# A factorisation loop over two images: image 1 moved half an iteration behind image 0, with other semaphores and tiles for the sums

### What does this kernel compute?

```python
def nnmf_conv(x, w):                       # 6 groups of channels, 3x3 windows
    wp = jnp.abs(w)
    wp = wp / jnp.maximum(wp.sum(axis=(1, 2, 3), keepdims=True), EPS)
    wt = transpose_kernel(wp, HEADS)
    x = x / jnp.maximum(x.sum(axis=1, keepdims=True), EPS)
    h = jnp.full((x.shape[0], cout, x.shape[2], x.shape[3]), 1.0 / cout, x.dtype)
    def step(h, _):
        recon = conv2d(h, wt, HEADS)
        nu = x / jnp.maximum(recon, EPS)
        h = h * conv2d(nu, wp, HEADS)
        h = h / jnp.maximum(h.sum(axis=1, keepdims=True), EPS)
        return (h, None)
    h, _ = lax.scan(step, h, None, length=25)
    return h
```

### Which lines change?

VectorE, ScalarE and TensorE get a new order of the same stages: image 1 runs about half an iteration behind image 0, and its last half iteration comes after the loop. The parts "two" and "four" change places for image 0. On TensorE the waits are on the constant 1, and the first product behind a wait takes 1 off the semaphore. `newton_product` and `seed_ratio` count on one semaphore (`tu`) in place of two, and `ratio` waits once. `factor_sums` makes two products of 64 output channels for each chunk in place of four of 32.

```diff
--- before.py
+++ after.py
@@ -263,7 +263,7 @@
             f_c f_y f_pool g_mm g_cmb g_log g_lgs f_s
             h_c h_sq h_var h_ln h_rs h_g h_xm h_put h_s1 h_s1r h_nx h_init rec0 r0
             j_back j_z2 j_c j_sq j_var j_ln j_rs j_yn j_zb k_bias k_bf k_fold k_f1 k_g k_f2 k_out""".split()
-        names += [f"{n}{j}" for j in range(IMGS) for n in """rec_four rec_two ln_four ln_two y_four y_two t_four t_two u_four u_two
+        names += [f"{n}{j}" for j in range(IMGS) for n in """rec_four rec_two ln_four ln_two y_four y_two tu_four tu_two
             nu_four nu_two cv_four cv_two hp_four hp_two hsum lns hrec hn_four hn_two""".split()]
         S = {n: ctx.enter_context(nc.semaphore(n)) for n in names}
         block = ctx.enter_context(nc.Block())
@@ -485,13 +485,15 @@
                 act.wait_ge(S[f"lns{j}"], i + 1)
                 nc.scalar.activation(sums[j], sums[j], ACT.Exp, scale=-1.0).then_inc(S[f"hrec{j}"], 1)
 
-            for i in range(ITERS):
-                if i:
-                    for part in range(2):
-                        for j in range(IMGS):
-                            seed(i, j, part)
-                for j in range(IMGS):
-                    inverse_sums(i, j)
+            inverse_sums(0, 0)
+            for i in range(1, ITERS):
+                seed(i, 0, 1)
+                seed(i, 0, 0)
+                inverse_sums(i - 1, 1)
+                seed(i, 1, 0)
+                inverse_sums(i, 0)
+                seed(i, 1, 1)
+            inverse_sums(ITERS - 1, 1)
 
 
             def centred_square(h):
@@ -779,24 +781,19 @@
                 chunks, tag = tagged(j, part)
                 dve.wait_ge(S["y_" + tag], i)
                 nc.vector.scalar_tensor_tensor(out=rt[:, j, chunks], in0=recon_of(j, chunks), scalar=TINY, in1=ry[:, j, chunks],
-                                               op0=ALU.add, op1=ALU.mult).then_inc(S["t_" + tag], 1)
+                                               op0=ALU.add, op1=ALU.mult).then_inc(S["tu_" + tag], 1)
 
             def seed_ratio(i, j, part):
                 chunks, tag = tagged(j, part)
+                dve.wait_ge(S["y_" + tag], i)
                 nc.vector.scalar_tensor_tensor(out=ru[:, j, chunks], in0=ry[:, j, chunks], scalar=INV_EPS, in1=nx[:, j, chunks],
-                                               op0=ALU.min, op1=ALU.mult).then_inc(S["u_" + tag], 1)
+                                               op0=ALU.min, op1=ALU.mult).then_inc(S["tu_" + tag], 1)
 
             def ratio(i, j, part):
                 chunks, tag = tagged(j, part)
-                dve.wait_ge(S["t_" + tag], i)
-                dve.wait_ge(S["u_" + tag], i)
+                dve.wait_ge(S["tu_" + tag], 2 * i)
                 nc.vector.scalar_tensor_tensor(out=nf[:, j, chunks], in0=rt[:, j, chunks], scalar=2.0, in1=ru[:, j, chunks],
                                                op0=ALU.subtract, op1=ALU.mult).then_inc(S["nu_" + tag], 1)
-
-            def quotient(i, j, part):
-                newton_product(i, j, part)
-                seed_ratio(i, j, part)
-                ratio(i, j, part)
 
             def update(i, j, part):
 
@@ -814,22 +811,41 @@
 
             for j in range(IMGS):
                 normalised_input(j)
-            for j in range(IMGS):
-                placed_input(j)
-                for part in range(2):
-                    first_ratio(j, part)
-
-            for i in range(ITERS):
-                if i:
-                    for part in range(2):
-                        for j in range(IMGS):
-                            quotient(i, j, part)
-                for part in range(2):
-                    for j in range(IMGS):
-                        update(i, j, part)
-                for j in range(IMGS):
-                    normalise(i, j, 0)
-                    normalise(i, j, 1)
+            placed_input(0)
+            first_ratio(0, 1)
+            first_ratio(0, 0)
+            placed_input(1)
+            update(0, 0, 0)
+            update(0, 0, 1)
+            first_ratio(1, 0)
+            normalise(0, 0, 1)
+            normalise(0, 0, 0)
+            first_ratio(1, 1)
+            for i in range(1, ITERS):
+                newton_product(i, 0, 1)
+                seed_ratio(i, 0, 1)
+                newton_product(i, 0, 0)
+                update(i - 1, 1, 0)
+                update(i - 1, 1, 1)
+                ratio(i, 0, 1)
+                seed_ratio(i, 0, 0)
+                ratio(i, 0, 0)
+                normalise(i - 1, 1, 0)
+                normalise(i - 1, 1, 1)
+                update(i, 0, 0)
+                update(i, 0, 1)
+                newton_product(i, 1, 0)
+                normalise(i, 0, 1)
+                seed_ratio(i, 1, 0)
+                normalise(i, 0, 0)
+                ratio(i, 1, 0)
+                seed_ratio(i, 1, 1)
+                newton_product(i, 1, 1)
+                ratio(i, 1, 1)
+            update(ITERS - 1, 1, 0)
+            update(ITERS - 1, 1, 1)
+            normalise(ITERS - 1, 1, 0)
+            normalise(ITERS - 1, 1, 1)
 
             for j in range(IMGS):
                 dve.wait_ge(S["j_back"], j + 1)
@@ -993,41 +1009,46 @@
                 mm.then_inc(S["d_f2"], 1)
 
 
-            def reconstruction(j, part):
+            def reconstruction(j, part, taken=None):
 
                 for n, (dy, dx) in enumerate(NEAR):
-                    for g in PART_GROUPS[part]:
+                    for k, g in enumerate(PART_GROUPS[part]):
                         (c, h), (q, to) = FACTOR_PLACE[g], RATIO_PLACE[g]
                         rows, out = half_parts(h), image[j][half_parts(to), q, 0:OCOL]
                         mm = nc.tensor.matmul(outer(out, dy, dx), band[rows, 1, c, n], square(hf[rows, j, c]), start=(n == 0),
                                               stop=(n == len(NEAR) - 1), skip_group_check=True)
+                        if taken and n == k == 0:
+                            mm.then_inc(S[taken], -1)
                 return mm
 
-            def reconstruct(i, j, part):
+            def reconstruct(j, part):
                 tag = ("four", "two")[part] + str(j)
-                pe.wait_ge(S["hn_" + tag], i)
-                reconstruction(j, part).then_inc(S["rec_" + tag], 1)
-
-            def correlate(i, j, part):
+                pe.wait_ge(S["hn_" + tag], 1)
+                reconstruction(j, part, "hn_" + tag).then_inc(S["rec_" + tag], 1)
+
+            def correlate(j, part):
 
                 tag = ("four", "two")[part] + str(j)
-                pe.wait_ge(S["nu_" + tag], i + 1)
+                pe.wait_ge(S["nu_" + tag], 1)
                 for n, (dy, dx) in enumerate(NEAR):
-                    for g in PART_GROUPS[part]:
+                    for k, g in enumerate(PART_GROUPS[part]):
                         (c, to), (q, h) = FACTOR_PLACE[g], RATIO_PLACE[g]
                         rows, out = half_parts(h), image[j][half_parts(to), c, 0:BCOL]
                         mm = nc.tensor.matmul(square(out), band[rows, 0, q, n], outer(nf[rows, j, q], dy, dx), start=(n == 0),
                                               stop=(n == len(NEAR) - 1), skip_group_check=True)
+                        if n == k == 0:
+                            mm.then_inc(S["nu_" + tag], -1)
                 mm.then_inc(S["cv_" + tag], 1)
 
-            def factor_sums(i, j, part):
-
-                pe.wait_ge(S["hp_" + ("four", "two")[part] + str(j)], i + 1)
+            def factor_sums(j, part):
+
+                tag = ("four", "two")[part] + str(j)
+                pe.wait_ge(S["hp_" + tag], 1)
                 for c in range(PARTS[part].start, PARTS[part].stop):
-                    for quarter in range(4):
-                        rows = slice(quarter * PCH, quarter * PCH + PCH)
-                        ones = slot_ones[:, quarter % 2 * PCH:quarter % 2 * PCH + PCH]
-                        mm = nc.tensor.matmul(sums[j][rows], ones, hf[:, j, c], start=(c == 0), stop=(c == PAIRS - 1))
+                    for half in range(2):
+                        mm = nc.tensor.matmul(sums[j][half_parts(half)], slot_ones, hf[:, j, c], start=(c == 0), stop=(c == PAIRS - 1))
+                        if half == 0 and c == PARTS[part].start:
+                            mm.then_inc(S["hp_" + tag], -1)
                 if part:
                     mm.then_inc(S[f"hsum{j}"], 1)
 
@@ -1093,23 +1114,32 @@
             put_input(0)
             put_input(1)
             keep_busy(6, 7)
-            for i in range(ITERS):
-                if i:
-                    for part in range(2):
-                        for j in range(IMGS):
-                            reconstruct(i, j, part)
-                for part in range(2):
-                    for j in range(IMGS):
-                        correlate(i, j, part)
-                for j in range(IMGS):
-                    factor_sums(i, j, 0)
-                    factor_sums(i, j, 1)
-
+            def last_half_of_image_1():
```

(24 more changed lines are left out.)

### What did one profiled run look like?

One profiled execution on the slowest core, in us unless ns is written; L12 is line 12 of the kernel. 1 busy time (PEld: TensorE's weight loads), 2 busy tenths in 40 slices (PEclk: granted clock), 3 DMA queues, 4 the chain that ended last, 5 costly groups with the idle time before them and its releaser, 6 DMA issues.

```text
span 241.5 us, 14232 instructions; the slowest of 8 cores (235.6 to 241.5 us)
## 1 busy us (share of the span) xinstructions
PE 201.5 (83%) x6534; PEld 167.2 (69%) x6534; DVE 144.1 (60%) x606; ACT 99.3 (41%) x359; POOL 11.3 (5%) x23
## 2 busy tenths in 40 slices
PE   7799999988778888887787788788788788898795
PEld 4457689677667677776676677677676677776473
DVE  1978773384565666665665666666655566676321
ACT  3485831614233444432434443243444334344371
POOL 4424200000000000000000000000000000000000
PEclk9979999999999999999999999999999999999959
DMA  6900000000000000000000000000000000000001
GB/s 137 293 12 1 3 1 3 0 3 5 3 5 7 3 5 5 3 5 4 5 4 5 5 3 5 7 3 5 3 5 5 4 7 5 3 5 5 4 0 33
DMA packets 1532, 3.76 MB, mean 16 GB/s; under 512 B 288, under 2 KB 800, under 8 KB 1472
## 3 DMA queue, kind: packets, MB, share of 16 engines
q1 hardware_dynamic: 1472, 2.85, 4.3%
HBM read 2.65 MB, written 0.20 MB: 12 GB/s over the span
## 4 chain that ended last, share of the span: by engine, by line
PE 56%; DVE 22%; ACT 12%; issue 6%; DMA 2%; DVEq 0%; SPq 0%
PE image L1019 20%; PE image L1002 10%; DVE nf L793 6%; PE sums L1030 5%; DVE rt L781 5%; DVE ru L786 5%; ACT ry L480 3%; DVE hf L812 3%; ACT ry L478 3%; PE sums L857 3%; ACT sums L486 2%; ACT sums L484 2%; PE image L1051 2%; DMA wqkv<-in_wqkv 2%; PE image L1128 1%
## 5 line engine op out<-in xcount | busy, mean ns | idle before, releaser
L1019 PE MATMUL image<-nf,band 64*64 64x64 f32 x2400 | 67.1, 224 | 14.8 <-DVE nf L793 11.7
L1019 PEld LDWEIGHTS image<-nf,band 64*64 64x64 f32 x2400 | 55.6, 134 | 25.5 <-DVE nf L793 17.6
L1002 PE MATMUL image<-hf,band 64*64 64x64 f32 x2352 | 55.3, 221 | 16.4 <-DVE hf L812 12.5
L1002 PEld LDWEIGHTS image<-hf,band 64*64 64x64 f32 x2352 | 50.1, 134 | 21.9 <-DVE hf L812 16.6
L484 ACT ACTIVATE sums<-sums 128x64 f32<-128x64 f32 x50 | 10.3, 207 | 81.4 <-PE sums L1030 81.2
L781 DVE SCALAR_TENSOR_TENSOR rt<-image,ry 128x162 f32<-128x162 f32 (+1 forms) x96 | 26.8, 280 | 26.0 <-ACT ry L480 26.0
L478 ACT ACTIVATE ry<-image 128x162 f32<-128x162 f32 (+1 forms) x96 | 25.1, 261 | 22.7 <-PE image L1002 22.5
L793 DVE SCALAR_TENSOR_TENSOR nf<-rt,ru 128x162 f32<-128x162 f32 (+1 forms) x96 | 27.5, 286 | 11.1 <-DVE ru L786 1.4
L812 DVE SCALAR_TENSOR_TENSOR hf<-sums,hf 128x128 f32<-128x128 f32 x100 | 19.6, 252 | 19.7 <-ACT sums L486 19.5
L480 ACT ACTIVATE ry<-ry 128x162 f32<-128x162 f32 (+1 forms) x96 | 29.3, 305 | 3.0
L805 DVE SCALAR_TENSOR_TENSOR hf<-image,hf 128x128 f32<-128x128 f32 (+1 forms) x100 | 21.7, 251 | 8.3 <-PE image L1019 8.0
(11 more groups left out here) (181 smaller groups left out, 162.5 us busy)
## 6 DMA issues: line engine op xcount, KB each, us to landing
band<-in_band SPq DMA_DIRECT2D x1, 768.0 KB, 8.2
con<-in_con SPq DMA_DIRECT2D x1, 456.0 KB, 5.6
w<-in_w SPq DMA_DIRECT2D x1, 336.0 KB, 6.8
w<-in_w SPq DMA_DIRECT2D x1, 288.0 KB, 6.4
xw<-in_xw SPq DMA_DIRECT2D x1, 192.0 KB, 2.7
x<-in_x SPq DMA_DIRECT2D x1, 192.0 KB, 5.8
out<-out_t SPq DMA_DIRECT2D x2, 96.0 KB, 1.7
vec<-in_vec SPq DMA_DIRECT2D x1, 160.5 KB, 2.6
```

Source lines behind the costliest of these rows:

```text
L1002: mm = nc.tensor.matmul(outer(out, dy, dx), band[rows, 1, c, n], square(hf[rows, j, c]), start=(n == 0), stop=(n == len(NEAR) - 1), skip_g ...
L1019: mm = nc.tensor.matmul(square(out), band[rows, 0, q, n], outer(nf[rows, j, q], dy, dx), start=(n == 0), stop=(n == len(NEAR) - 1), skip_g ...
```

### How long did it take before?

| | |
|---|---|
| time, median of 3 runs | 242.41 us (240.82 to 242.76) |
| profiled execution, its own time | 243.24 us |
| its span on the slowest core (235.6 to 241.5 us over the cores) | 241.5 us |
| TensorE products, busy | 201.5 us (83%), 6534 instructions |
| VectorE, busy | 144.1 us (60%), 606 instructions |
| ScalarE, busy | 99.3 us (41%), 359 instructions |
| chain of waits, by engine | TensorE 56%, VectorE 22%, ScalarE 12%, issue 6% |
| instruction queue | 51 transfers, 0.84 MB |

### Faster or slower?

Change in run time: +3.7%.

The changed kernel took 251.27 us (median of 4 runs, 249.38 to 252.91) beside 242.58 us before: a ratio of 1.037, 95% interval 1.028 to 1.046. It is slower. The profiled execution's slowest core spans 249.6 us.

What follows compares the result with a forecast made beforehand. The loop was taken as bound by dependences, with TensorE close behind. Gains of 0.35 + 0.2 + 0.03 = 0.58 us over 24 iterations, 14 us, less about 3 us at the end, net 11 us: 231.4 us, range 222 to 240.

Steps and rivals of the forecast that it cites:

- I give nothing for them: TensorE's "issue" pieces in the loop, such as 0.69 us: should shrink a little with 48 fewer instructions, counted as no gain.
- The idle behind VectorE comes back in part: TensorE's idle in the loop, 1.3 us an iteration: 0.3 to 0.4 us comes back by the half-iteration offset between images.
- the 11 us forecast: Whole kernel: net gain, from 14 us over 24 iterations less about 3 us for image 1's last half iteration.
- The shared semaphore's 0.03 us: In the loop: sharing one semaphore removes a wait of about 0.03 us an iteration.
- Larger sums shorten their piece by 0.2 us an iteration: TensorE's sums, 24 to 12 instructions an image: half the time over the fixed tail goes, some 0.2 us an iteration.
- The serial chain across the images: Loop: each half iteration chains correlation, update, ratio, correlation, 7.2 us an iteration; 249 us with drain; slower given 0.09.
- The 3 us for the last half iteration of image 1: After the loop: image 1's last half iteration runs almost alone and gives back about 3 us of the gain.

### Why was the prediction wrong?

The forecast was 231.4 us, 222 to 240; the kernel took 251.27 us, slower where faster was forecast. The main cause: the product behind each of TensorE's waits now also takes 1 off the semaphore, and its wait becomes an instruction of its own, 296 in all. TensorE's instructions come in blocks of 256, and with these waits among them the next block arrives late: TensorE stands still at the ends of blocks for about 27 us a core, after 8.1 us before. With counts that grow, as before the change, and everything else of the change kept, the kernel took 226.85 us; so this one part costs 24.4 us and the rest of the change gains 15.75 us.

*"I give nothing for them", said of the pieces in which TensorE waits for nothing the profile shows.* This is the step that failed. Such pieces were expected to shrink a little with a shorter stream. On the slowest core they rose from 5.2 to 20.2 us. Their place shows what they are: the 15 longest between 60 and 225 us lie a multiple of 256 instructions apart. With a second wait, met long before, put alone ahead of each real one the kernel took 247.02 us, 20.2 us over the one with growing counts, and the pauses at block ends grew by 19.4 us a core (5.9 to 25.3). With the real wait alone it took 254.44 us. Where more instructions of the same kind were added and no wait stood alone (the sums in quarters in place of halves, order and growing counts kept), they cost 13 ns each; these waits cost 68 to 93 ns each. The diff showed the new waits and decrements, and the forecast has no term for them.

*The idle behind VectorE comes back in part, 0.35 us an iteration.* This was right in direction and near in size. TensorE's waiting for VectorE's results, as a mean of the eight cores, went from 26.0 us before to 15.8 us after the change, 10.2 us or 0.43 us in each of 24 iterations. With growing counts it is 17.4 us, the iteration 6.10 us (1,574 products of `correlate` in 100 us, 96 an iteration) instead of 7.05, and the gain larger than the 11 us forecast. The shared semaphore's 0.03 us was not measured by itself.

*Larger sums shorten their piece by 0.2 us an iteration.* This was wrong in kind: the piece did not get shorter. In the old order the sums' busy time stayed, 0.91 us an iteration with quarters and 0.92 us with halves (13.7 us for the 358 products of 100 us, 24 an iteration). Their piece on the chain of waits stayed too: 0.52 us with 24 products before, and with halves in the old order:

```profile
126.86 0.52 PE sums L1028 x12
```

What halves gave was 1,200 instructions less to fetch. With the old order kept that was worth 2.0 us (240.16 us beside 242.16 us): the pauses at block ends went from 8.1 to 0.1 us a core, but TensorE then waited longer for VectorE. The new order with growing counts and quarters took 242.58 us beside 242.16 us, no gain: TensorE stood at the ends of its blocks for 20.1 us a core, after 8.1. The forecast added two terms that depend on each other: both parts together, with growing counts, gave 15.75 us.

*The serial chain across the images, the way named for ending slower, with 249 us.* The time came near it by luck, for another reason: with the same order and growing counts an iteration takes 6.10 us, not 7.2. The 3 us for the last half iteration of image 1 were not measured by themselves.

Left open: how a wait instruction, even a met one, makes the next block late. The traces show only that the transfer of the next block starts later after the current block began, 1.4 us (median) with the met waits alone and 1.5 us in the changed kernel, against 1.0 us with growing counts. No run put another kind of instruction in the waits' place. That an instruction with both a wait and a decrement cannot hand its wait to the weight load is read from the instruction counts (with the decrement moved one product on, 50 of the 296 are left). That kernel took 235.09 us, 8.2 us more than the one with growing counts; whether the 50 waits or the decrements cost these is open.

### What carries over to other kernels?

When an engine runs thousands of tiny instructions, count them as a resource: compare the page's instruction total with what the diff should give, and look whether "issue" pauses lie a fixed number of instructions apart. A semaphore edit that looks free can turn carried waits into instructions of their own, so keep counts that grow (226.85 us here), or keep the update off the instruction behind the wait (235.09 us here, against 251.27 us with it there). Two changes that each remove a different limit can be worth nothing alone and much together; test them together before dropping either.

### What did the runs show of the hardware?

The instruction queue moves 16 KB at a time, and TensorE's pauses lie 256 instructions apart. In all of these kernels a block that TensorE had to wait for began 2.4 to 2.6 us (median) after its transfer started, so the start of the transfer sets the pause. With the new order, growing counts and quarters, 310 of 384 ends of blocks on the eight cores had a pause of over 0.15 us, and a block took 3.63 us on average: there the supply of instructions was the limit most of the time. Before the change a block took 3.70 us with 137 pauses in 384 ends, and with the new order, growing counts and halves 3.68 us with 116 in 344, so there the supply and the waits for other engines share the limit. In the changed kernel, with its 296 waits, a block took 4.22 us, with 288 pauses in 360 ends.

A wait instruction of its own cost (247.02 - 226.85) us / 296 = 68 ns when it was met long before, and (254.44 - 226.85) us / 296 = 93 ns when it was the real one, though its record is 51 ns long and lies beside other work. The Trainium skill ("Runtime: NRT & Kernel Launch", section Instruction fetch mechanics) gives as the reason for hidden fetches that dispatch is slower than the fill. In these runs it was at times faster: with the new order, growing counts and the sums in quarters, and no such wait in the loop, the pauses at block ends were 20.1 us a core.
